# A graph layer with residual norm: column quarters on partition quarters, loads of whole rows issued by GpSimd, x kept on chip

## The chip, the cores and the metric

The kernel runs on one core of one Trainium2 chip. The metric is device time in microseconds (us). Most executions of one kernel agree within 0.3%. The kernel before was timed three times: 717.26, 719.33 and 719.58 us, median 719.33.

## The reference

```python
keep = (u >= 0.1)                         # u, x: 8192 x 64 float32
x_drop = x * keep / 0.9
agg = adj @ x_drop                        # adj: 8192 x 8192 float32, 268.4 MB
y = x + agg
out = (y - mean(y)) / sqrt(var(y) + 1e-5) # over the 64 columns of each row
```

Nothing in the kernels uses that most of adj is zero: every element is read from HBM once and multiplied.

## The kernel before

The product contracts over the columns of adj, and TensorE contracts over partitions, so adj has to lie on chip with its columns on the partitions. It comes from HBM with its rows on the partitions, and VectorE turns it in 32x32 blocks (`nc.vector.transpose`, L236). Such a turn moves nothing between the four partition quarters: after it, each quarter of 32 partitions holds the same columns, for another 32 rows of each tile of 128.

**Tiling.** 4 groups of 2048 rows by 8 chunks of 1024 columns, 32 chunks in all (`n = g * C + c`). A chunk comes in two halves of 4 MB, each 128 partitions x 8 rows x 1024 columns, in runs of 4096 bytes (L166); the last two chunks come in pieces of 2 MB (L171). The ring `adj_in` has 3 slots of 4 MB. A turn covers 128 x 2048 elements, 8 for a chunk, 256 in all. A matmul has 32 partitions of contraction, 64 columns of x as weights and 512 rows of adj moving: 4 partition quarters times 2 output halves of 64 partitions make 8 places in the array, each with its own sums (`acc`, 4 PSUM banks).

**x.** Since each partition quarter needs all columns' x, each chunk's masked x (L221) is copied to all four quarters by TensorE with a selection matrix (`spread_step`, L336), and ScalarE copies that from PSUM to `x_rep` (L193). This is done again for every chunk of every group. The residual x is loaded again for each group (L413).

**End of a group.** ScalarE copies the sums (L205), TensorE adds the two halves with `fold` and turns them back into rows (L372), VectorE adds the residual and takes statistics (L243 to L258, for the last group L282 to L294), GpSimd takes the root (L418, L436) and normalises, and the rows are stored.

**Order.** Each engine's program is a written order with semaphores. SyncE issues every adj load and waits until VectorE has turned the half that lay in the slot (`wait_free`). VectorE waits for each load (L231) and, from chunk 1 on, for TensorE's use of the quarter that it overwrites (L233). TensorE waits for each quarter's turns (L350).

Of the kernel before, what the change touches and what calls it, by code (L numbers as in the profile page):

```python
# [15 lines left out]
ALU = mybir.AluOpType  # L16
COPY = mybir.ActivationFunctionType.Copy

P = 128
Q = 4  # L20
B = 32
P_DROP = 0.1
# [3 lines left out]
def build(nc, x, adj, u, out):  # L26
    N, D = x.shape
    E = 2
    RE = 8
    G = 4  # L30
    ROWS = N // G
    TILES = ROWS // P
    KC = 1024
    C = N // KC
    CHUNKS = G * C
    BLOCKS = KC // (2 * B * E)
    CW = KC // (P * E)
    COLS = TILES * B
    HALVES = TILES // RE
    RING = 3  # L40
    SPAN = TILES * D
    TH = TILES // 2
    PIECE = CW * E * D
    STAGES = 4
    TURNS = Q * HALVES
    LC = CHUNKS - 1
    assert COLS == 512 and PIECE == 512 and SPAN == 2 * 512 and HALVES == 2 and TH == RE and BLOCKS == 2 * Q
# [9 lines left out]
    x_v = x.rearrange("(w p e) d -> p w (e d)", p=P, e=RE)  # L57
    out_v = out.rearrange("(w p e) d -> p w (e d)", p=P, e=RE)

    with ExitStack() as ctx:  # L60
# [8 lines left out]

        adj_in = sb("adj_in", [P, RING, RE, KC])  # L70
# [3 lines left out]
        sel = sb("sel", [P, P])  # L74
        fold = sb("fold", [P, D])
        sums = sb("sums", [P, TILES * P])

        x_in = sums[:, :].rearrange("p (i f) -> p i f", f=PIECE)
        h = sb("h", [P, SPAN])
        stats = sb("stats", [P, TILES, 6])  # L80
        mean_var = sb("mean_var", [P, TILES, 2])
        var_eps = sb("var_eps", [P, TILES])
        neg_half = sb("neg_half", [P, TILES])
        rstd = sb("rstd", [P, TILES])
        acc = [psum(f"acc{i}", [P, 512]) for i in range(Q)]
        spread = [psum(f"spread{i}", [P, 512]) for i in range(Q)]
        agg = spread[0:2]

        adj_loaded = [sem(f"adj_loaded{i}") for i in range(RING)]
        x_loaded = [sem(f"x_loaded{i}") for i in range(C)]  # L90
        h_loaded = sem("h_loaded")
# [39 lines left out]
        def turn_order(n):  # L131
            return PIECE_ORDER if n >= LC - 1 else HALF_ORDER if n == LC - 2 else TURN_ORDER

# [353 lines left out]
```

## Time and profile before

| what | value |
|---|---|
| median of 3 runs | 719.33 us (717.26 to 719.58) |
| the profiled execution, its own time | 717.6 us |
| its span (first to last instruction) | 715.5 us |
| DMA, mean over the span | 278.00 MB, 389 GB/s |
| VectorE busy | 594.7 us, 83% |
| TensorE busy | 550.2 us, 77% |
| ScalarE, GpSimd busy | 75.3 us, 42.8 us |

The page gives the busy time of each engine, the span in 40 slices, the DMA queues, the chain that ended last, and groups of like instructions (count, busy time, mean ns of one, idle time before them and what ended it). q1 holds the DMAs that SyncE issues, q10 those of ScalarE, q0 those of GpSimd. In the slices a digit is a tenth of busy share. "PEclk" is the granted TensorE clock, 1.00 for full speed (2.4 GHz).

### The profile page before, as it was taken

The numbers are of one execution on the slowest core, as the hardware profiler recorded it, in microseconds if no ns is written. First come the engines' busy times: TensorE is split into PE (matmuls) and PEld (weight loads), VectorE is DVE, ScalarE is ACT, GpSimd is POOL, SyncE is SP. The second block draws the span as 40 slices with busy tenths as digits, with TensorE's granted clock in tenths as the row PEclk, the third lists the DMA queues.
The fourth block names the chain that finished last, engine by engine and source line by source line (L and its number), as shares of the span: only waits on it lengthen the run. The fifth ranks groups of instructions, "written<-read, shape, count | busy, mean of one in ns | idle before, by whom it ended". The sixth has DMA issues, their size and how long they took to land.

```text
span 715.5 us, 18464 instructions
## 1 busy us (share of the span) xinstructions
PE 550.2 (77%) x8704; PEld 213.9 (30%) x8704; DVE 594.7 (83%) x415; ACT 75.3 (11%) x145; POOL 42.8 (6%) x48
## 2 busy tenths in 40 slices
PE   1196687987779798686878977787777988877974
PEld 0032223333224233232224333222232432323333
DVE  0496888898888989887879998887987898999886
ACT  1101111001121100111120111111012111001101
POOL 4001000000000000040000000021000000004002
PEclk9998899999999989898998999899898999989997
DMA  9999999999999999999999999999999999999970
GB/s 325 386 387 396 409 408 409 408 408 409 406 404 408 401 400 409 403 393 411 408 408 405 402 405 409 405 405 399 409 407 406 398 405 408 409 404 373 389 278 32
DMA packets 75163, 278.00 MB, mean 389 GB/s; under 512 B 1488, under 2 KB 3536, under 8 KB 75088
## 3 DMA queue, kind: packets, MB, share of 16 engines
q1 hardware_dynamic: 70864, 268.70, 95.0%
q0 software_dynamic: 1968, 6.82, 2.7%
q8 instruction: 68, 1.11, 0.6%
q10 hardware_dynamic: 2256, 1.31, 0.6%
q14 instruction: 7, 0.06, 0.0%
HBM read 274.73 MB, written 2.10 MB: 387 GB/s over the span
## 4 chain that ended last, share of the span: by engine, by line
DMA 66%; DVE 13%; PE 11%; issue 9%; DVEq 0%; ACTq 0%
DMA adj_in<-adj 62%; DVE adj_t L236 12%; PE acc L344 9%; DMA x_drop<-u 4%; PE spread L372 1%; PE spread L344 1%; DVE stats L286 0%; PE acc L372 0%; DVEq L233 0%; DVE mean_var L289 0%; DVE h L282 0%; DVE h L294 0%; DVE x_drop L221 0%; DVEq L60 0%; ACTq L147 0%
## 5 line engine op out<-in xcount | busy, mean ns | idle before, releaser
L236 DVE STREAM_TRANSPOSE adj_t<-adj_in 128x2048 f32<-128x2048 f32 x256 | 567.4, 2278 | 92.7 <-DMA adj_in<-adj 82.3
L344 PE MATMUL acc<-adj_t,x_rep 32*64 32x512 f32 (+1 forms) x8192 | 495.6, 638 | 127.1 <-DVE adj_t L236 127.1
L344 PEld LDWEIGHTS acc<-adj_t,x_rep 32*64 32x64 f32 x8192 | 186.1, 143 | 433.7 <-issue 269.1
L193 ACT ACTIVATE x_rep<-spread 128x512 f32<-128x512 f32 x128 | 66.2, 606 | 542.6 <-PE spread L336 542.6
L336 PE MATMUL spread<-x_drop,sel 32*128 32x512 f32 x256 | 38.4, 671 | 28.2 <-DVE x_drop L221 28.2
L418 POOL TENSOR_TENSOR rstd<-var_eps,neg_half 128x16 f32<-128x16 f32 x3 | 8.8, 2931 | 554.7 <-DVE var_eps L258 554.7
L336 PEld LDWEIGHTS spread<-x_drop,sel 32*128 32x128 f32 x256 | 10.4, 190 | 54.2 <-DVE x_drop L221 30.6
L221 DVE SCALAR_TENSOR_TENSOR x_drop<-x_drop,sums 128x512 f32<-128x512 f32 x8 | 5.3, 660 | 22.2 <-DMA x_drop<-u 22.2
L205 ACT ACTIVATE sums<-acc 128x512 f32<-128x512 f32 x16 | 8.3, 602 | 79.4 <-PE acc L344 50.9
L372 PEld LDWEIGHTS spread<-fold,sums 128*128 128x128 f32 x96 | 10.9, 192 | 2.4 <-issue 2.4
L372 PE MATMUL spread<-fold,sums 128*128 128x64 f32 x96 | 11.4, 276 | 0.0
L147 POOL DMA_DIRECT2D sums<-x x6 | 4.7, 784 | 41.3 <-DVE x_drop L221 40.6
L436 POOL TENSOR_TENSOR rstd<-var_eps,neg_half 128x4 f32<-128x4 f32 (+1 forms) x3 | 4.0, 1349 | 45.2 <-DVE var_eps L291 45.2
L249 DVE BATCH_NORM_STATS2 stats<-h 128x6 f32<-128x64 f32 x48 | 6.4, 206 | 0.0
L424 POOL TENSOR_TENSOR h<-h,rstd 128x1024 f32<-128x1024 f32 x3 | 5.7, 1904 | 0.4
L420 POOL TENSOR_TENSOR h<-h,mean_var 128x1024 f32<-128x1024 f32 x3 | 5.7, 1903 | 0.0
L148 POOL DMA_DIRECT2D x_drop<-u x6 | 4.5, 751 | 0.0
L413 POOL DMA_DIRECT2D h<-x x4 | 2.9, 724 | 25.2 <-DMA out<-h 25.2
L243 DVE SCALAR_TENSOR_TENSOR h<-spread,h 128x512 f32<-128x512 f32 x6 | 3.8, 667 | 0.0
L344 PE MATMUL spread<-adj_t,x_rep 32*64 32x256 f32 x128 | 3.8, 377 | 0.0
L372 PE MATMUL acc<-fold,sums 128*128 128x64 f32 x32 | 3.8, 276 | 0.0
L372 PEld LDWEIGHTS acc<-fold,sums 128*128 128x128 f32 x32 | 3.6, 192 | 0.4 <-issue 0.4
(23 smaller groups left out, 24.9 us busy)
## 6 DMA issues: line engine op xcount, KB each, us to landing
adj_in<-adj SPq DMA_DIRECT2D x60, 4096.0 KB, 18.7
adj_in<-adj SPq DMA_DIRECT2D x8, 2048.0 KB, 17.3
h<-x POOLq DMA_DIRECT2D x4, 512.0 KB, 8.2
sums<-x POOLq DMA_DIRECT2D x6, 256.0 KB, 6.7
x_drop<-u POOLq DMA_DIRECT2D x6, 256.0 KB, 7.7
out<-h POOLq DMA_DIRECT2D x3, 512.0 KB, 8.9
sums<-x ACTq DMA_DIRECT2D x2, 256.0 KB, 12.2
x_drop<-u ACTq DMA_DIRECT2D x2, 256.0 KB, 20.0
```

The costliest lines, as they stand in the source:

```text
L147: eng.dma_start(x_in[:, i % STAGES, :].rearrange("p (w f) -> p w f", w=CW), x_k[i]).then_inc(x_loaded[i], 16)
L193: nc.scalar.activation(x_rep[:, s % 2, q, :], spread[q][:, :], COPY).then_inc(spread_copied, 1)
L205: nc.scalar.activation(dst, acc[q][:, :].rearrange("f (n r) -> f n r", r=B), COPY).then_inc(sums_copied, 1)
L221: nc.vector.scalar_tensor_tensor(out=x_drop[:, i, :], in0=x_drop[:, i, :], scalar=P_DROP, in1=x_in[:, i % STAGES, :], op0=ALU.is_ge, op1=A ...
L236: nc.vector.transpose(dst[:, i], src[:, q // E, q % E]).then_inc(turned, 1)
L249: nc.vector.bn_stats(out=stats[:, n, :], in_=h[:, n * D:(n + 1) * D]).then_inc(stats_ready, 1)
L336: last = nc.tensor.matmul(spread[q][:, :], sel[part, :], x_drop[part, s % C, :], start=True, stop=True)
L344: return nc.tensor.matmul(bank[r][half * D:(half + 1) * D, dst_cols], x_rep[part, (g * C + c) % 2, kq, col:col + D], adj_t[part, q, k * CO ...
L372: last = nc.tensor.matmul(dst[:, k * D:(k + 1) * D], sums[:, n * P:(n + 1) * P], fold[:, :], start=True, stop=True)
L418: nc.gpsimd.tensor_tensor(rstd[:, :], var_eps[:, :], neg_half[:, :], ALU.pow).then_inc(rstd_ready, 1)
L420: nc.gpsimd.tensor_tensor(h_rows, h_rows, mean_var[:, :, 0:1].broadcast_to([P, TILES, D]), ALU.subtract).then_inc(centred, 1)
L424: nc.gpsimd.tensor_tensor(h_rows, h_rows, rstd[:, :].rearrange("p (n d) -> p n d", d=1).broadcast_to([P, TILES, D]), ALU.mult).then_inc(ro ...
```

## The change

The kernel is rewritten around another layout. The elements computed and the arithmetic on them stay (the order of additions differs).

- **Layout.** The four partition quarters hold the four quarters of the columns. A slab (`m`, `n`) is 32 whole rows of adj: partition 32w + r holds row r's columns 2048w to 2048w + 2047, one run of 8192 bytes. After the turn, the 128 partitions hold 128 different columns, and one matmul contracts over all 128.
- **Loads of adj.** 252 slabs of 1 MB and the last 4 cut in three pieces each (`LAST_CUTS`: half, quarter, quarter), all issued by GpSimd, into a ring of 12 slots of 1 MB. The source pattern of a load is 4 column quarters x 32 rows x 2048 elements; the target is 128 partitions x 2048. The first waits for the third load of x.
- **Groups.** 64 groups of 128 rows, 4 slabs each. A group is turned into one of two halves of `adj_t`, contracted with 64 matmuls of 128 partitions x 64 columns x 128 rows that alternate between the upper and lower 64 output partitions, copied by ScalarE (128 x 128) and folded by one matmul during the next group.
- **x.** Loaded once, in 512-byte runs, on 32 partitions per load: x by SyncE, u by ScalarE. `x_sb` stays and is the residual. There is no spread, no `x_rep`, no second load of x.
- **Ends.** Statistics by parts of 8 groups, the last 8 groups in parts of 4, 3 and 1. Stores in 512-byte runs, one DMA per partition quarter, issued by ScalarE (the last ones also by SyncE).

```diff
-    adj_v = adj.rearrange("(g i p e) k -> g i p e k", i=HALVES, p=P, e=RE)
...
-    x_k = x.rearrange("(c w p e) d -> c p w (e d)", w=CW, p=P, e=E)
-    u_k = u.rearrange("(c w p e) d -> c p w (e d)", w=CW, p=P, e=E)
...
+    W = N // Q
+    BANDS = W // (B * E)
+    GROUPS = N // P
+    BLOCKS = W // B
+    SLABS = GROUPS * Q
+    RING = 12
+    PART = 8
+    XJ = 4
+    PIECES = BANDS // XJ
+    LG = GROUPS - 1
...
+    adj_v = adj.rearrange("(n j r e) (w c) -> j e n w r c", n=Q, r=B, e=E, w=Q)
+    x_v = x.rearrange("(n j s e) d -> n s j (e d)", n=Q, s=B, e=E)
+    u_v = u.rearrange("(n j s e) d -> n s j (e d)", n=Q, s=B, e=E)
+    out_v = out.rearrange("(n j s e) d -> n s j (e d)", n=Q, s=B, e=E)
+
+    PARTS = tuple((t * PART, (t + 1) * PART) for t in range(GROUPS // PART - 1)) + (
+        (LG - 7, LG - 3), (LG - 3, LG), (LG, LG + 1))
+    POOL_PARTS = len(PARTS) - 2
+
+    LAST_CUTS = ((0, W // 2), (W // 2, 3 * W // 4), (3 * W // 4, W))
...
-        adj_t = sb("adj_t", [P, Q, BLOCKS * COLS])
-        x_drop = sb("x_drop", [P, C, PIECE])
-        x_rep = sb("x_rep", [P, 2, Q, PIECE])
...
+        adj_in = sb("adj_in", [P, RING, W])
+        adj_t = sb("adj_t", [P, 2, BLOCKS * P])
+        x_sb = sb("x_sb", [P, BLOCKS * D])
+        x_drop = sb("x_drop", [P, BLOCKS * D])
+        sums = sb("sums", [P, 2, P])
...
+        def load_x(eng, n):
+            eng.dma_start(x_sb[n * B:(n + 1) * B, :].rearrange("p (j f) -> p j f", f=E * D), x_v[n]).then_inc(x_loaded[n], 16)
+
+        def load_u(eng, n):
+            eng.dma_start(x_drop[n * B:(n + 1) * B, :].rearrange("p (j f) -> p j f", f=E * D), u_v[n]).then_inc(u_loaded[n], 16)
+
+        def store_rows(eng, n, j, bands, done):
+
+            lo = cols_of(2 * j).start
+            eng.dma_start(out_v[n][:, j:j + bands, :],
+                          h[n * B:(n + 1) * B, lo:lo + bands * E * D].rearrange("p (j f) -> p j f", f=E * D)).then_inc(done, 16)
...
-                        sp.dma_start(adj_in[:, m % RING, :, :], adj_v[g, i, :, :, c * KC:(c + 1) * KC]).then_inc(adj_loaded[m % RING], 16)
...
+            for n in (0, 1, 2, 3):
+                load_x(sp, n)
+            sp.wait_ge(last_rows, 4)
+            for n in (0, 1):
+                store_rows(sp, n, LG // E, 1, last_stored)
+            sp.wait_ge(last_stored, 4 * 16)
...
-                for q in range(Q):
-                    nc.scalar.activation(x_rep[:, s % 2, q, :], spread[q][:, :], COPY).then_inc(spread_copied, 1)
...
+            def copy_sums(m):
+                act.wait_ge(group_used, m + 1)
+                if m >= 2:
+                    act.wait_ge(folded, m - 1)
+                nc.scalar.activation(sums[:, m % 2, :], acc[m % 2][:, 0:P], COPY).then_inc(sums_copied, 1)
...
+            for n in (2, 3, 0, 1):
+                load_u(act, n)
+            for m in range(GROUPS):
+                copy_sums(m)
+                if m % PART == 5 and m > PART:
+                    store_part(m // PART - 1)
+            store_part(POOL_PARTS - 1)
...
-                src = adj_in[:, slot, :, :].rearrange("p n (a k s e) -> p a e n k s", k=BLOCKS, s=B, e=E)
-                dst = adj_t[:, q, :].rearrange("p (k i n r) -> p i n k r", k=BLOCKS, i=HALVES, n=TH, r=B)
-                nc.vector.transpose(dst[:, i], src[:, q // E, q % E]).then_inc(turned, 1)
...
+            def turn(m, n, lo=0, hi=W):
+                src = adj_in[:, (m * Q + n) % RING, lo:hi].rearrange("p (j s e) -> p e j s", s=B, e=E)
+                dst = adj_t[:, m % 2, :].rearrange("p (j e n r) -> p n e j r", e=E, n=Q, r=B)
+                nc.vector.transpose(dst[:, n, :, lo // (B * E):hi // (B * E)], src).then_inc(turned, 1)
...
+                bank = agg[t % 2][:, 0:(hi - lo) * D]
+                nc.vector.scalar_tensor_tensor(out=h[:, part_cols(t)], in0=bank, scalar=1.0 / (1.0 - P_DROP),
+                                               in1=x_sb[:, lo * D:hi * D], op0=ALU.mult, op1=ALU.add).then_inc(h_ready, 1)
...
+            def normalise_last(t):
+                dve.wait_ge(rstd_ready, t + 1)
+                for m in range(*PARTS[t]):
+                    k = m % (2 * PART)
+                    nc.vector.tensor_scalar(h[:, cols_of(m)], h[:, cols_of(m)], mean_var[:, k, 0:1], rstd[:, k:k + 1],
+                                            ALU.subtract, ALU.mult).then_inc(last_rows, 1)
...
+                    i = m * Q + n
+                    dve.wait_ge(adj_loaded[i % RING], (i // RING + 1) * 16)
+                    if n == 0 and m >= 2:
+                        dve.wait_ge(group_used, m - 1)
+                    turn(m, n)
+            dve.wait_ge(group_used, LG - 1)
+            for a, (lo, hi) in enumerate(LAST_CUTS):
+                for n in range(Q):
+                    dve.wait_ge(last_loaded[a][n], 16)
+                    turn(LG, n, lo, hi)
+            for t in (POOL_PARTS, POOL_PARTS + 1):
+                add_residual(t)
+                row_stats(t, *PARTS[t])
+                aggregate_stats(t)
+                add_eps(t)
+                normalise_last(t)
...
-                    last = nc.tensor.matmul(spread[q][:, :], sel[part, :], x_drop[part, s % C, :], start=True, stop=True)
...
-                return nc.tensor.matmul(bank[r][half * D:(half + 1) * D, dst_cols],
-                                        x_rep[part, (g * C + c) % 2, kq, col:col + D],
-                                        adj_t[part, q, k * COLS:(k + 1) * COLS][:, cols], start=start, stop=stop)
...
+                return nc.tensor.matmul(acc[m % 2][half * D:(half + 1) * D, 0:P], x_drop[:, k * D:(k + 1) * D],
+                                        adj_t[:, m % 2, k * P:(k + 1) * P], start=start, stop=stop)
...
+            def contract(m):
+                pe.wait_ge(turned, (m + 1) * Q)
+                if m >= 2:
+                    pe.wait_ge(sums_copied, m - 1)
                 for k in range(BLOCKS):
+                    if m == 0 and k % (XJ * E) == 0:
+                        pe.wait_ge(x_dropped, k // (XJ * E) + 1)
+                    if m > 0 and k == BLOCKS // 4:
+                        fold_group(m - 1)
+                    last = product(m, k, k < 2, k >= BLOCKS - 2)
+                last.then_inc(group_used, 1)
+
+            for m in range(LG):
+                contract(m)
+            pe.wait_ge(sums_copied, LG - 1)
+            for a, (lo, hi) in enumerate(LAST_CUTS):
+                pe.wait_ge(turned, LG * Q + (a + 1) * Q)
+                for k in range(lo // B, hi // B):
+                    if k == BLOCKS // 4:
+                        fold_group(LG - 1)
+                    last = product(LG, k, k < 2, k >= BLOCKS - 2)
+            last.then_inc(group_used, 1)
+            fold_group(LG)
...
-            def load_residual(g):
-                pool.dma_start(h[:, :].rearrange("p (w f) -> p w f", f=RE * D),
-                               x_v[:, g * HALVES:(g + 1) * HALVES, :]).then_inc(h_loaded, 16)
...
+            pool.wait_ge(x_loaded[2], 16)
+            for m in range(LG):
+                for n in range(Q):
+                    i = m * Q + n
+                    if i >= RING:
+                        pool.wait_ge(turned, i - RING + 1)
+                    pool.dma_start(adj_in[:, i % RING, :], adj_v[m // E, m % E, n]).then_inc(adj_loaded[i % RING], 16)
+                t = (m - PART - 7) // PART
+                if t >= 0 and m == t * PART + PART + 7:
+                    normalise(t)
+            for a, (lo, hi) in enumerate(LAST_CUTS):
+                for n in range(Q):
+                    i = LG * Q + n
+                    if a == 0:
+                        pool.wait_ge(turned, i - RING + 1)
+                    pool.dma_start(adj_in[:, i % RING, lo:hi], adj_v[LG // E, LG % E, n][:, :, lo:hi]).then_inc(last_loaded[a][n], 16)
+            normalise(POOL_PARTS - 2)
+            normalise(POOL_PARTS - 1)
+            for t in (POOL_PARTS, POOL_PARTS + 1):
+                root(t)
```

How the instructions stand on the engines around the change. First TensorE, from its start, in the kernel before (x8 and the like count Matmul calls, each of which is two MATMUL and two LDWEIGHTS in the trace; `spread` and `x_rep` are the copies of x):

```order
1 L336 MATMUL spread<-x_drop,sel 128x512 x8
2 L344 MATMUL acc<-adj_t,x_rep 64x512 x128
3 L336 MATMUL spread<-x_drop,sel 128x512 x4
4 L344 MATMUL acc<-adj_t,x_rep 64x512 x128
5 L336 MATMUL spread<-x_drop,sel 128x512 x4
```

and in the changed kernel (L267 is `product`, L278 `fold_group`):

```order
1 L267 MATMUL acc<-adj_t,x_drop 64x128 x80
2 L278 MATMUL agg<-fold,sums 128x64
3 L267 MATMUL acc<-adj_t,x_drop 64x128 x64
4 L278 MATMUL agg<-fold,sums 128x64
5 L267 MATMUL acc<-adj_t,x_drop 64x128 x64
```

The number of matmuls stays at 4096, each with a quarter of the moving rows and four times the contraction; one fold now stands in each group, a quarter of the way into the next.

GpSimd in the changed kernel, from its constants on, with what each instruction waits for (SyncE, which issued all adj loads before, now issues 4 loads of x and 2 stores):

```order
10 L329 AFFINE_SELECT fold<-fold 128x64 [waits const_step]
11 L338 DMA adj_in<-adj 128x1x2048 [waits x_loaded2]
12 L338 DMA adj_in<-adj 128x1x2048 x11
13 L338 DMA adj_in<-adj 128x1x2048 [waits turned] x52
14 L309 TENSOR_TENSOR rstd<-var_eps,neg_half 128x8 [waits var_ready]
15 L316 TENSOR_TENSOR h<-h,mean_var 128x512
16 L320 TENSOR_TENSOR h<-h,rstd 128x512 [waits centred,rstd_ready]
17 L338 DMA adj_in<-adj 128x1x2048 [waits turned] x32
```

The adj loads have moved into the queue of the engine that also normalises rows: six times three such operations stand between the loads, and the loads behind them wait for them.

## Rows read from the trace of the kernel before

**Rows 1.** The page: DMA queues (packets, MB, share of 16 engines), the last chain.

```profile
q1 hardware_dynamic: 70864, 268.70, 95.0%
q0 software_dynamic: 1968, 6.82, 2.7%
q8 instruction: 68, 1.11, 0.6%
q10 hardware_dynamic: 2256, 1.31, 0.6%
DMA 66%; DVE 13%; PE 11%; issue 9%; DVEq 0%; ACTq 0%
```

**Rows 2.** Stretches: busy us and count by engine, PEclk, DMA share, GB/s.

```profile
0.00:20.00 20.00, 2.09 (x8) 0.52 (x8) 1.57 (x2) 3.35 (x5) 7.79 (x22) 1.00 0.93 331
...
100.00:200.00 100.00, 80.59 (x1272) 30.66 (x1280) 86.79 (x41) 10.32 (x20) 0.00 (x0) 0.91 1.02 408
...
387.20:390.80 3.60, 3.60 (x32) 3.55 (x32) 3.60 (x2) 0.00 (x0) 0.00 (x0) 1.00 1.04 416
```

**Rows 3.** The waits, over the whole span: total us, times, longest.

```profile
DVE adj_t L236 <- DMA adj_in<-adj: 82.3, 36, 5.2
DVE adj_t L236 <- PE acc L344: 10.3, 9, 3.1
```

**Rows 4.** Groups of instructions by line and shape, over the span.

```profile
L236 DVE STREAM_TRANSPOSE adj_t<-adj_in 128x2048 f32<-128x2048 f32 x256 | 567.4, 2278 | 92.7 <-DMA adj_in<-adj 82.3 <-PE acc L344 10.3
...
L243 DVE SCALAR_TENSOR_TENSOR h<-spread,h 128x512 f32<-128x512 f32 x6 | 3.8, 667 | 0.0
```

**Rows 5.** The start in order of time: start us, us, engine, line.

```profile
14.01 0.69 DVE L221 SCALAR_TENSOR_TENSOR x_drop<-x_drop,sums 128x512 f32<-128x512 f32 x1 [14.01 <-DMA x_drop<-u]
...
19.12 2.31 DVE L236 STREAM_TRANSPOSE adj_t<-adj_in 128x2048 f32<-128x2048 f32 x1 [4.42 <-DMA adj_in<-adj]
```

**Rows 6.** TensorE, weights and turns, in order of time from 640 us.

```profile
638.66 6.66 DVE L236 STREAM_TRANSPOSE adj_t<-adj_in 128x2048 f32<-128x2048 f32 x3
...
660.48 0.18 PEld L344 LDWEIGHTS acc<-adj_t,x_rep 32*64 32x64 f32 x8 [0.25 <-issue]
...
660.90 0.18 PEld L344 LDWEIGHTS acc<-adj_t,x_rep 32*64 32x64 f32 x8 [0.25 <-issue]
...
701.76 3.65 PEld L372 LDWEIGHTS acc<-fold,sums 128*128 128x128 f32 x32 [0.39 <-issue]
```

**Rows 7.** The last 21 us in order of time.

```profile
695.29 4.51 DVE L236 STREAM_TRANSPOSE adj_t<-adj_in 128x2048 f32<-128x2048 f32 x2 [0.68 <-DMA adj_in<-adj]
...
705.74 0.64 DVE L289 BATCH_NORM_AGGREGATE mean_var<-stats 128x2 f32<-128x6 f32 x8
...
706.95 0.60 DVE L286 BATCH_NORM_STATS2 stats<-h 128x6 f32<-128x64 f32 x4
...
709.83 1.38 POOL L436 TENSOR_TENSOR rstd<-var_eps,neg_half 128x4 f32<-128x4 f32 x1 [0.51 <-DVE var_eps L291]
...
712.62 0.35 SPq L143 DMA_DIRECT2D out<-h  x1
```

**Rows 8.** DMA issues: KB each, us to landing; GpSimd's time to issue one.

```profile
adj_in<-adj SPq DMA_DIRECT2D x60, 4096.0 KB, 18.7
...
out<-h SPq DMA_DIRECT2D x1, 256.0 KB, 2.5
...
L148 POOL DMA_DIRECT2D x_drop<-u x6 | 4.5, 751 | 0.0
...
L424 POOL TENSOR_TENSOR h<-h,rstd 128x1024 f32<-128x1024 f32 x3 | 5.7, 1904 | 0.4
```

**Rows 9.** More groups: the last root on GpSimd, the last residual, ScalarE's copy.

```profile
L205 ACT ACTIVATE sums<-acc 128x512 f32<-128x512 f32 x16 | 8.3, 602 | 79.4 <-PE acc L344 50.9 <-issue 28.5
...
L436 POOL TENSOR_TENSOR rstd<-var_eps,neg_half 128x4 f32<-128x4 f32 x2 | 2.4, 1192 | 0.5 <-DVE var_eps L291 0.5
...
L282 DVE SCALAR_TENSOR_TENSOR h<-acc,h 128x256 f32<-128x256 f32 x2 | 0.8, 418 | 0.0
```

More of the change, by code:

```diff
@@ L217, in _ @@
+            act.wait_ge(last_rows, 3)
+            for n in range(Q):
+                store_rows(act, n, LG // E - 1, 1, ahead_stored)
+            act.wait_ge(last_rows, 4)
+            for n in (2, 3):
+                store_rows(act, n, LG // E, 1, last_stored)
+            act.wait_ge(last_stored, 4 * 16)
+            act.wait_ge(ahead_stored, Q * 16)
+            for b in range(2):
+                act.wait_ge(out_stored[b], POOL_PARTS // 2 * Q * 16)
         @block.vector
@@ L306, in _ @@
-            for q in range(Q):
-                dve.wait_ge(sums_copied, (G - 1) * Q + q + 1)
-                dst = sums[:, :].rearrange("f (n q r) -> f q n r", q=Q, r=B)[:, q, TH:TILES]
-                nc.vector.tensor_tensor(dst, spread[q][:, 0:COLS // 2].rearrange("f (n r) -> f n r", r=B), dst,
-                                        ALU.add).then_inc(last_added, 1)
-            dve.wait_ge(h_loaded, G * 16)
-            for part in range(len(LAST_PARTS)):
-                last_rows_part(part)
@@ L361, in contract_last @@
-            def contract_last(q, i):
-                pe.wait_ge(turned, turns(LC, q, i))
-                for k in range(BLOCKS):
-                    for r in range(Q):
-                        last = product(spread if i else acc, G - 1, C - 1, q, k, r, slice(0, COLS // 2),
-                                       slice(i * COLS // 2, (i + 1) * COLS // 2),
-                                       i == 1 and q == E and k < 2, q == Q - 1 and k >= BLOCKS - 2)
-                last.then_inc(last_used, 1)
@@ L370, in fold_tiles @@
-            def fold_tiles(dst, tiles, done):
-                for k, n in enumerate(tiles):
-                    last = nc.tensor.matmul(dst[:, k * D:(k + 1) * D], sums[:, n * P:(n + 1) * P], fold[:, :], start=True, stop=True)
-                last.then_inc(done, 1)
-            def fold_group(g):
-                pe.wait_ge(const_ready, 3)
-                pe.wait_ge(sums_copied, (g + 1) * Q)
-                pe.wait_ge(spread_copied, ((g + 1) * C + 2) * Q)
-                for b in range(2):
-                    fold_tiles(agg[b], range(b * TH, (b + 1) * TH), agg_ready)
@@ L428, in store, with root @@
[L428 to L436 removed]
+            def root(t):
+                tiles = part_tiles(t)
+                pool.wait_ge(var_ready, t + 1)
+                nc.gpsimd.tensor_tensor(rstd[:, tiles], var_eps[:, tiles], neg_half[:, tiles], ALU.pow).then_inc(rstd_ready, 1)
@@ new lines, in _ @@
+            for a, (lo, hi) in enumerate(LAST_CUTS):
+                for n in range(Q):
+                    i = LG * Q + n
[5 more added lines that the diff above has]
+            for t in (POOL_PARTS, POOL_PARTS + 1):
+                root(t)
```

406 lines of the change are left out of this document (109 added, 297 removed).

## The prediction

> **What bounds the kernel now.** I read the page's DMA queues first. SyncE's queue takes 95.0% of the 16 engines' span, and the four large queues together 98.9%; DMA is 66% of the chain that ended last [rows 1]. In a steady stretch the DMA share is 1.02 at 408 GB/s, against 0.93 and 331 GB/s in the first 20 us [rows 2]. Then the waits: VectorE waited 82.3 us for adj loads and 10.3 us for TensorE [rows 3]. VectorE is the nearest other bound: 256 turns keep it busy 567.4 us [rows 4]. So the time is a saturated DMA stream up to the last load, and then a tail in which DMA does nothing: VectorE takes up the last piece at 695.29 us, and the span ends at 715.5. That is 20.2 us. The reader should keep these two parts apart, for the change works on both.
>
> The sum is made against the profiled execution: 717.6 us, 2.1 us of it outside the span. The median of the runs shown is 719.33, 1.7 above.
>
> **Loads of adj: runs of 8192 bytes for 4096.** The same 268.4 MB go in 32768 runs instead of 65536. Two queues of the trace give a price per run. On q1, 95.0% of 715.5 us on 16 engines over 70864 packets is 153.5 ns for 3792 bytes on average. On q10, 0.6% over 2256 packets is 30.4 ns for 581 bytes [rows 1]. A line through both is 38.3 ns for 1000 bytes and 8.1 ns for the packet. By it a run of 4096 bytes takes 165 ns and one of 8192 takes 322 ns: 676 us of DMA before, 659.5 after, 16 us less. No row shows a packet of 8192 bytes, and none shows adj loaded by GpSimd. The low end is the best rate of any stretch, 416 GB/s [rows 2], which is 645 us. The high end is the price of GpSimd's own queue: q0 took 2.7% for 6.82 MB [rows 1], 2.83 us for a MB, which would be 760 us. I take 659.5, since most bytes of rows 1 lie on that line and q0's bytes were small loads among others; 760 is kept as a rival.
>
> **x, u, stores.** Before, x and u come once and x a second time as residual; q0 and q10 together take 3.3% of the span, 23.6 us [rows 1]. After, 8192 packets of 512 bytes for x and u, at 27.7 ns on that line, are 14.2 us, and 4096 of the stores 7.1 us: 21.3 in all, 2 us less. Instruction fetch (q8, 4.3 us) is left as it is. With rounding the sum of DMA work falls from 707.9 to 685: 23 us.
>
> **The start.** VectorE must now mask all of x (8 operations of 0.69 us) before its first turn, and the first adj load waits for the third load of x. The first turn stood at 19.12 us [rows 5]; it will stand at about 25. This costs the DMA stream nothing as long as x and u fill it meanwhile, and the ring takes 12 MB ahead as before. Then VectorE has to be able to follow: 256 turns at 2.22 (three in 6.66 [rows 6]) are 568 us, and 64 times the statistics at 0.15 and 0.08 [rows 7] and ten residual operations of up to 0.67 [rows 4] are 21. From 25 us on that ends at 614, against a last load at 672. So VectorE has 58 us to spare. I assume that a turn costs the same in the new pattern, since it has as many elements with the same step of 2; it could rise by 10% before it decides.
>
> **TensorE.** A place in the array gives 512 moving columns in 0.42 us: eight matmuls start 0.42 us apart from the next eight [rows 6]. 128 columns are then 105 ns. A group has 128 of them in the trace (each Matmul is two), two side by side (lower and upper 64 outputs): 6.7 us. Weights: 32 loads of 128 columns with their matmuls take 3.65 us, 114 ns each [rows 6], so 64 columns about 57 ns, 7.3 us a group, beside the matmuls. A group's loads take 10.5 us (672/64). At the granted clock of 0.91 [rows 2] TensorE needs 8.0 us of them, and the fold within a group some 0.3. It stays hidden. The spread matmuls and ScalarE's copies disappear, hidden before and worth nothing now.
>
> **GpSimd.** An issue took 751 ns, and a normalising operation over 1024 columns 1904 ns [rows 8], so four loads are 3 us in 10.5, and a part's three operations some 4 us, once in eight groups. Behind them adj loads are queued, and VectorE waits for those; 12 slabs of lead are 31 us, which covers it.
>
> **The tail.** After the last quarter-width slabs land: 4 turns of 0.56 (a quarter of 2.22), 2.2 us; then VectorE's part of 3 tiles, 0.42 + 0.45 + 0.24 + 0.2, the root on GpSimd 1.2 [rows 9] and three short operations of 0.2, 3.1 us together, in which TensorE's last 32 matmuls (1.7), the copy (under 0.6 [rows 9]) and the fold are hidden; then the last tile the same way, 0.3 + 0.15 + 0.08 + 0.2 + 1.2 + 0.2 = 2.1; the store 2.5 [rows 8]; handoffs some 1. That is 11 us instead of 20.2. Before, half of a 2 MB piece in four rows of turns, 128 matmuls, 16 folds and whole tiles of statistics stood there [rows 7].
>
> **Sum.** 717.6 - 23 (DMA) - 9.2 (tail) = 685.4. Forecast 685 us, with its own range from 668 (adj at 416 GB/s, 14 us less) to 702 (no gain from longer runs, 16 more).
>
> **Rival 1, slower: the loads get in each other's way.** Before, the pattern on both sides of a load began with a long dimension. Now the source begins with the 4 column quarters, and the partitions are filled in 32s. If a load is no longer spread over all engines in a way in which each writes where no other does, runs wait for each other. It decides from 4.9% on: 32 us of gain over 659.5. If a run took 1.2 times as long, the time is 685 + 132 = 817; if two always met, twice as long, 1345. For it: the order of the pattern, and a margin of only 5%. Against it: with 12 loads in flight engines can drift apart.
>
> The Trainium skill, "DMA: Bandwidth & Descriptors", section "Why a DMA increments its semaphore by 16 and not by 1", says that a transfer is cut over the largest number of engines up to 16 that divides the slowest dimension of both patterns, and that on GpSimd's path these are consecutive engines from a rotating start. By that rule a load here runs on 4 engines, four loads at a time are needed to fill 16, and the same loads from SyncE would always sit on the same 4. "SBUF — State Buffer", section "Door 1: The DMA port swizzle", adds that partitions p and p + 32 share a port, which is this rival's collision. No row of the kernel before shows either.
>
> **Rival 2, slower: GpSimd's queue keeps its price.** 2.83 us a MB is 760 us for adj, 100.5 more: 786. For it: it is the only row on that queue. Against it: those 6.82 MB were loads of 256 and 512 KB with runs of 512 and 2048 bytes.
>
> **Rival 3, slower: TensorE becomes the bound.** If the two halves of the outputs do not run side by side, a group is 128 x 105 ns = 13.4 us: 64 of them 860, with start and tail 893. Against it: eight matmuls at once, on two output halves, are what rows 6 show.
>
> **Rival 4, even: a stretch of 3 to 6%** of the adj runs eats the gain: 705 to 725.
>
> **Chances.** Forecast 0.52. Better than 668: 0.06. Rival 1 0.18, rival 2 0.12, rival 3 0.04, rival 4 0.08 (half of it within 0.3% of no change, which is about what a measurement can tell; 0.03 faster, 0.01 slower). Faster 0.61, same 0.04, slower 0.35. The range goes from 660, below the better case, to 810, above rival 2: outside are 0.01 below and 0.18 above, the larger stretches of rival 1 and rival 3.
>
> **What would show it.** Right: the queue of GpSimd with 268 MB at about 95% of the span and 410 to 420 GB/s in a steady stretch; VectorE waits for adj loads by more than 40 us; its first turn near 25 us; 11 us from the last turn's start to the end; TensorE 7 to 8 us a group. Wrong: a DMA share near 1 with fewer GB/s, or packets of twice the time, is rival 1; packets of 4096 bytes on q0 near 180 ns is rival 2; VectorE waiting for `group_used` is rival 3. A turn much over 2278 ns would void the VectorE step.

## The result: 3.15 times the time, at a full DMA share

| what | before | after |
|---|---|---|
| median of 4 runs | 719.25 us (717.26 to 719.58) | 2290.93 us (2254.17 to 2582.59) |
| ratio, after over before | | 3.152 (95%: 3.123 to 3.182) |
| the profiled execution, its span | 717.6, 715.5 | 2254.2, 2252.1 |

The ratio leaves out the two slowest executions of after, at 2303.98 and 2582.59 us. The forecast was 685 us, in a range of 660 to 810. The time is far above both.

The page of the changed kernel: VectorE, DMA share and GB/s in 40 slices, GpSimd's DMA queue, VectorE's turns and GpSimd's issues with the idle time before them, and at the end the time from issue to landing.

```profile
span 2252.1 us, 17720 instructions
...
DVE  0111111112211122113122223223333343344445
...
DMA  9999999999999999999999999999999999999997
GB/s 129 74 76 78 82 79 78 79 80 81 85 89 92 92 91 95 98 99 103 106 109 116 114 127 121 124 135 147 150 152 153 162 168 178 180 200 204 208 218 158
...
q0 software_dynamic: 137344, 268.86, 100.5%
...
L185 DVE STREAM_TRANSPOSE adj_t<-adj_in 128x2048 f32<-128x2048 f32 (+2 forms) x264 | 578.7, 2227 | 1623.7 <-DMA adj_in<-adj 1623.3
...
L338 POOL DMA_DIRECT2D adj_in<-adj x252 | 169.3, 672 | 1975.1 <-DVE adj_t L185 1962.3
...
adj_in<-adj POOLq DMA_DIRECT2D x252, 1024.0 KB, 98.2
```

The queue carries the same 268 MB as [rows 1] had on q1, and its packets take all of the 16 engines' time, but for over three times as long. VectorE waits 1623 us for adj, against 82.3 in [rows 3]. Its whole turns cost what they did in [rows 4], 2.29 us for 2.28 (the 2227 ns of the line above mixes in 12 shorter ones). GpSimd issues a load in 0.67 us and waits 1962 us for free slots, so it is never late. The engines of the DMA are busy and move little: that is the first sign named for rival 1.

The GB/s line holds a second fact that no rival had. The rate begins at 74 and climbs, with small dips, to 218. A fixed price for each run can't do that.

The stretches of the same trace: width; PE, PEld, DVE, ACT and POOL busy; PEclk, DMA share, GB/s.

```profile
40.00:100.00 60.00, 9.46 (x128) 9.22 (x128) 8.89 (x4) 0.28 (x1) 2.68 (x4) 0.97 1.04 74
...
300.00:700.00 400.00, 78.75 (x1040) 73.71 (x1040) 65.65 (x47) 2.22 (x8) 19.44 (x30) 0.59 1.03 83
...
1800.00:2200.00 400.00, 174.64 (x2340) 163.12 (x2340) 170.75 (x119) 4.99 (x18) 64.89 (x89) 0.72 1.03 193
```

A run's time follows from two columns: 8192 bytes x 16 engines x DMA share / rate (in a stretch in which adj is nearly all that moves). That is 1.84 us at 40 to 100 us, 1.63 at 300 to 700 us, 0.70 near the end. The forecast had 0.322. All sizes of a run below are worked out in this way.

A load here also has many more packets: q0 has 137344, where 256 loads have 32768 runs of 8192 bytes. Those under 512 bytes are 104832 on the page of after and 4992 where the same queue loads 128 rows (e1, below). They carry nearly nothing (0.4 MB: 268.86 against 268.45), and they are not what costs the time: e4 below has as many of them at 1409.0 us, and in m3 the loads that SyncE issues come almost without them and take as long as GpSimd's.

### The profile page after: what moved, and what is told of

It reads as the page before. It is cut to its first block, busy times and chain, and to the rows that moved or that the text cites. A ratio compares the mean times of both kernels' runs of the same rounds, so it can differ in the third digit from the quotient of the medians.

```text
span 2252.1 us, 17720 instructions
## 1 busy us (share of the span) xinstructions
PE 620.3 (28%) x8320; PEld 581.0 (26%) x8320; DVE 601.8 (27%) x424; ACT 19.0 (1%) x65; POOL 207.9 (9%) x298
## 2 busy tenths in 40 slices
DMA packets 150472, 276.27 MB, mean 123 GB/s; under 512 B 104832, under 2 KB 117120, under 8 KB 118144
## 3 DMA queue, kind: packets, MB, share of 16 engines
q0 software_dynamic: 137344, 268.86, 100.5%
## 4 chain that ended last, share of the span: by engine, by line
another core or an unknown queue 71%; DVE 22%; issue 4%; DMA 3%; POOL 0%; ACTq 0%; POOLq 0%; DVEq 0%
DVE adj_t L185 21%; DMA adj_in<-adj 2%; DMA x_drop<-u 1%; DVE stats L199 0%; DVE x_drop L179 0%; POOL adj_in L347 0%; DVE h L193 0%; DVE mean_var L206 0%; ACTq L120 0%; POOL rstd L309 0%; POOLq L52 0%; DVE var_eps L211 0%; DVE h L217 0%; DVEq L249 0%
## 5 line engine op out<-in xcount | busy, mean ns | idle before, releaser
L267 PE MATMUL acc<-adj_t,x_drop 128*64 128x128 f32 x8192 | 591.9, 314 | 1626.1 <-DVE adj_t L185 1626.1
L185 DVE STREAM_TRANSPOSE adj_t<-adj_in 128x2048 f32<-128x2048 f32 (+2 forms) x264 | 578.7, 2227 | 1623.7 <-DMA adj_in<-adj 1623.3
L267 PEld LDWEIGHTS acc<-adj_t,x_drop 128*64 128x64 f32 x8192 | 554.1, 162 | 1647.0 <-DVE adj_t L185 1641.1
L338 POOL DMA_DIRECT2D adj_in<-adj x252 | 169.3, 672 | 1975.1 <-DVE adj_t L185 1962.3
L278 PE MATMUL agg<-fold,sums 128*128 128x64 f32 x128 | 37.2, 385 | 0.5 <-ACT sums L145 0.5
L145 ACT ACTIVATE sums<-acc 128x128 f32<-128x128 f32 x64 | 17.7, 277 | 2219.6 <-PE acc L267 2219.6
L278 PEld LDWEIGHTS agg<-fold,sums 128*128 128x128 f32 x128 | 26.8, 262 | 18.8 <-issue 18.8
L309 POOL TENSOR_TENSOR rstd<-var_eps,neg_half 128x8 f32<-128x8 f32 (+3 forms) x10 | 14.1, 1408 | 47.0 <-DVE var_eps L211 46.9
L347 POOL DMA_DIRECT2D adj_in<-adj x12 | 8.0, 675 | 16.4 <-DVE adj_t L185 16.4
L320 POOL TENSOR_TENSOR h<-h,rstd 128x512 f32<-128x512 f32 (+1 forms) x8 | 7.9, 988 | 1.2
L316 POOL TENSOR_TENSOR h<-h,mean_var 128x512 f32<-128x512 f32 (+1 forms) x8 | 7.9, 985 | 0.0
```

The lines of the kernel that those rows point to most:

```text
L145: nc.scalar.activation(sums[:, m % 2, :], acc[m % 2][:, 0:P], COPY).then_inc(sums_copied, 1)
L185: nc.vector.transpose(dst[:, n, :, lo // (B * E):hi // (B * E)], src).then_inc(turned, 1)
L267: return nc.tensor.matmul(acc[m % 2][half * D:(half + 1) * D, 0:P], x_drop[:, k * D:(k + 1) * D], adj_t[:, m % 2, k * P:(k + 1) * P], star ...
L278: nc.tensor.matmul(agg[t % 2][:, k * D:(k + 1) * D], sums[:, m % 2, :], fold[:, :], start=True, stop=True).then_inc(folded, 1)
L309: nc.gpsimd.tensor_tensor(rstd[:, tiles], var_eps[:, tiles], neg_half[:, tiles], ALU.pow).then_inc(rstd_ready, 1)
L316: nc.gpsimd.tensor_tensor(rows, rows, mean_var[:, tiles, 0:1].broadcast_to([P, hi - lo, D]), ALU.subtract).then_inc(centred, 1)
```

## The experiments

The rivals: the distance of the source's rows, GpSimd's queue, the size of the runs, and the other steps of the forecast. Each kernel ran once. Two runs of kernels with such loads can differ by as much as the executions of after in the table, 15%; smaller differences between them are not taken as shown.

### m1_shapes: loads alone, by shape

No product. GpSimd issues loads one after another, then with four in flight.

```python
low[0:64, :]      <- k4[i, 0:2]   # 512 KB, two quarters, one load at a time
middle[32:96, :]  <- k4[i, 0:2]   # the same on partitions 32 to 95
full[:, :]        <- k4[i]        # the slab of after, one load at a time
rows[:, :]        <- k16[i]       # 128 rows of one column quarter
full_four, rows_four              # the last two, four in flight
quarter[0:32, :]  <- k4[i, 0]     # 256 KB, 32 partitions, one load at a time
```

> No product is computed: the kernel loads parts of adj with GpSimd in seven ways, one after the other, and then copies x to out. Theory A (shape and place: a load whose source begins with the column quarters is carried by few engines, and two engines that write partitions 32 apart hold each other up): 64 partitions 0 to 63 take about 21 us a load, the same bytes to partitions 32 to 95 about 10 us; all 128 in column quarters, one at a time, about 21 us; 128 rows of one column quarter about 3 to 5 us; four column-quarter loads in flight, over 10 us a load; four loads of 128 rows in flight, 2.6 us a load. Theory B (source rows far apart in HBM): the rows here are near each other, so the two 64-partition loads take the same time and column quarters cost no more than 128 rows. Theory C (GpSimd's queue or runs of 8192 bytes are slow by themselves): four loads of 128 rows in flight take 6 to 9 us each.

The issues of this kernel: KB each, median us to landing.

```profile
full_four<-adj POOLq DMA_DIRECT2D x24, 1024.0 KB, 23.2
rows_four<-adj POOLq DMA_DIRECT2D x24, 1024.0 KB, 9.7
full<-adj POOLq DMA_DIRECT2D x6, 1024.0 KB, 18.5
rows<-adj POOLq DMA_DIRECT2D x6, 1024.0 KB, 5.0
low<-adj POOLq DMA_DIRECT2D x6, 512.0 KB, 17.7
middle<-adj POOLq DMA_DIRECT2D x6, 512.0 KB, 12.8
```

The same MB takes 18.5 us as a slab and 5.0 as 128 rows. The 512 KB load is the clean pair: same source, same size, 17.7 us on partitions 0 to 63 and 12.8 on 32 to 95. At two engines, 32 runs of 0.315 us each are 10.1 us, which with some 2.7 around them is the 12.8. In the first case the engines stand at p and p + 32, and it costs 4.9 us more. The seventh kind, 32 partitions alone, landed in 3.4 us.

The slabs with four in flight, GpSimd's issues (start us, us, count, idle time before); each is the first of a round of four:

```profile
331.71 2.72 POOL L79 DMA_DIRECT2D full_four<-adj  x4 [4.70 <-DMA rows<-adj]
380.04 0.67 POOL L79 DMA_DIRECT2D full_four<-adj  x1 [45.61 <-DMA full_four<-adj]
407.55 0.67 POOL L79 DMA_DIRECT2D full_four<-adj  x1 [20.72 <-DMA full_four<-adj]
431.91 0.67 POOL L79 DMA_DIRECT2D full_four<-adj  x1 [14.00 <-DMA full_four<-adj]
455.28 0.67 POOL L79 DMA_DIRECT2D full_four<-adj  x1 [12.68 <-DMA full_four<-adj]
478.62 0.67 POOL L79 DMA_DIRECT2D full_four<-adj  x1 [12.52 <-DMA full_four<-adj]
```

The first four are issued 0.67 us apart, and the next can be issued at 380.04, when the first has landed: 48 us, over twice what one alone takes, or 12 us for each load. But this lasts two rounds. From 407.55 on a round takes 24 to 23 us, under 6 us for each load, where over 10 had been expected: with four in flight, each issued when one has landed, the loads part by themselves within 80 us. After, which keeps 12 queued, needs 2 ms for that.

### e1_rows128: the same kernel with loads of 128 rows

```diff
-    adj_v = adj.rearrange("(n j r e) (w c) -> j e n w r c", n=Q, r=B, e=E, w=Q)
+    adj_v = adj.rearrange("(g p) (w c) -> g w p c", p=P, w=Q)
```

A slab is 128 rows of one column quarter instead of 32 rows of all four; bytes, runs of 8192 bytes, ring, queue and all engine work stay. The sums are then not those of the reference.

> The changed kernel, but a slab is 128 rows of one column quarter instead of 32 rows of four: same bytes, same run length, same queue and engine work. What is summed is not the reference's product. A: DMA runs at 410 to 420 GB/s, about 685 us. B: faster than 2254 too, since rows are nearer, 700 to 1500. C: stays at about 2250 us.

687.4 us, beside 717.7 for before. Its page, then the stretch from 100 to 600 us in the columns above, then VectorE's waits.

```profile
GB/s 239 410 420 421 420 419 420 419 420 421 420 421 419 421 419 422 418 422 419 419 423 421 419 418 421 422 418 419 421 422 420 420 420 420 421 420 421 417 294 36
...
q0 software_dynamic: 37504, 268.45, 94.2%
...
100.00:600.00 500.00, 410.39 (x6370) 384.10 (x6370) 462.03 (x305) 13.60 (x50) 126.76 (x215) 0.93 1.01 420
...
DVE adj_t L185 <- DMA adj_in<-adj: 44.5, 173, 1.5
```

A run takes 0.315 us on GpSimd's queue. One line of the change, the order in which the load's partitions take their source, is worth 1567 us (2254.2 - 687.4). The rest of the rewritten kernel comes to what the forecast's sum said, if not in every term (below).

### e2_near_rows: the source's rows next to each other

```diff
-    adj_v = adj.rearrange("(n j r e) (w c) -> j e n w r c", n=Q, r=B, e=E, w=Q)
+    adj_v = adj.rearrange("(s r) (w c) -> s w r c", r=B, w=Q)
```

The 32 rows of a slab are neighbours in HBM, one contiguous MB; the pattern still begins with the four quarters. Sums as in e1.

> The changed kernel, but a slab is 32 neighbouring rows (1 MB in one piece) and slabs follow one another in HBM; pattern of the load, engines and partitions as in the changed kernel. The rows of x no longer fit them, so the output is not the reference's. A: no change, 2000 to 2400 us. B: about 700 us. C: no change.

2336.1 us at 118 GB/s, q0 at 100.6%. With the source gathered in one MB it is no faster than after, whose slab steps over one row in two. The distance in HBM is not the cause.

### e3_quarters: four loads of 32 partitions

Each slab is loaded by four DMAs of 256 KB, one for each partition quarter; quarters 0 and 1 by SyncE, 2 and 3 by GpSimd. The sums are the reference's.

```diff
-                    pool.dma_start(adj_in[:, i % RING, :], adj_v[m // E, m % E, n])...
+                    for w in quarters:
+                        eng.dma_start(adj_in[w * B:(w + 1) * B, i % RING, :], adj_v[m // E, m % E, n, w])...
```

> The changed kernel with each slab loaded as four loads of 32 partitions (one column quarter each), quarters 0 and 1 by SyncE and 2 and 3 by GpSimd. A: a load of 32 partitions has the same long dimension on both sides, so all engines carry it, but they write one half of the places at a time: from 700 us (the two queues complement each other) to 1330 (every run twice as long). B: no change, about 2250. C: about half of 2250 or more, since half of the bytes stay on GpSimd's queue.

1046.8 us. The DMA share is 1.02 at 268 GB/s between 100 and 600 us, so a run takes 0.50 us. That rules out theory B, which expected no change, and with e6 below theory C. Theory A has it like this: each load begins with 32 rows and goes over 16 engines, but they stand on 32 partitions, which are 8 places, two engines at each. If all 16 are at one such load at a time, 268 GB/s over 8 places are 33.5 at a place. No run shows whether they are, as the two queues may also be served side by side.

### m2_in_step: how many may walk together

No product. Loads of 512 KB to partitions 32 to 95, two engines each and never at p and p + 32. One, two, four and eight in flight; then eight whose issues are 2.06 us apart (a GpSimd operation stands between them).

> No product is computed. Loads of 64 partitions (32 to 95, 2 quarters x 32 rows, 512 KB) by GpSimd, the kind that took 12.8 us alone, with 1, 2, 4 and 8 in flight, and then 8 in flight with about 1.7 us between the first issues instead of 0.7. Theory A (engines walk through the partitions in the same order and those at the same place share it): with 8 in flight a load takes 40 us or more from issue to landing, and the spaced ones clearly less, down to 15 us. Rival theory D (the cost is only that of two engines 32 partitions apart, whatever the start): 8 in flight take about 13 us a load, spaced or not. Rival theory E (many open loads of few engines cost in themselves): 8 in flight take over 30 us, spaced or not.

GpSimd's issues at the change from four to eight in flight, and the last stretch's start: start us, us, count, idle time before.

```profile
318.49 0.65 POOL L67 DMA_DIRECT2D flight<-adj  x1 [1.46 <-DMA flight<-adj]
332.36 4.58 POOL L69 DMA_DIRECT2D flight<-adj  x7 [13.22 <-DMA flight<-adj]
360.66 1.30 POOL L69 DMA_DIRECT2D flight<-adj  x2 [23.72 <-issue]
```

Up to four in flight a load lands in 13 to 15 us, nearly as alone, though the first four issues are only some 0.65 us apart. In the next stretch seven loads are issued from 332.36 on, and the eighth only at 360.66, after 23.72 us in which the profile shows nothing that GpSimd waited for. So seven are in flight on 14 engines. They land after 27.7 to 38.3 us, median 37.9, where theory A had 40 or more. With 2.06 us between the issues (from 414.49) the first lands after 15.4 us, and theories D and E, for which the spacing makes no difference, fall. With so many in flight the distance in time decides. It is not the whole rule: four at 0.65 us go nearly free, for which theory A has no reason.

### e4_staggered: only the first three issues set apart

```diff
                     pool.dma_start(adj_in[:, i % RING, :], adj_v[m // E, m % E, n])...
+                    if i < 3:
+                        space()      # two GpSimd operations, one after the other
```

After, with some 4 us behind each of the first three loads. Nothing else differs; all later loads are issued as in after.

> The changed kernel, with two short GpSimd operations (about 4 us) after each of the first three adj loads, nothing else. A: the four sets of engines start at different places and keep the distance, so the rate is 200 to 265 GB/s from the start and the time 1050 to 1500 us. D and E: no change, 2200 to 2600 us.

1409.0 us, 845 less than after's 2254.2, for some 12 us of waiting at the start. The GB/s line of its page:

```profile
GB/s 192 196 199 202 204 216 213 209 210 224 225 209 209 211 217 202 183 180 194 199 187 166 169 172 185 185 176 180 201 205 185 184 189 215 230 204 202 211 218 98
```

It starts at 192 and stays between 166 and 230, where after stood at 74 from the second slice on and took 2 ms to come to 218. So the slow start is a state of the engines relative to each other, and not a property of the load. No step of the prediction had such a state. The upper level is about the same in both. By the theory, four loads at four parts of their walk stand at 8 of the 16 places, two engines at each; no run shows the places themselves.

### e5_sync_loads: the slabs of after, issued by SyncE

```diff
+                    sp.dma_start(adj_in[:, i % RING, :], adj_v[m // E, m % E, n])...
-                    pool.dma_start(adj_in[:, i % RING, :], adj_v[m // E, m % E, n])...
```

> The changed kernel with its adj loads issued by SyncE instead of GpSimd, same patterns. If on SyncE's queue a load of 4 quarters always sits on the same 4 engines, DMA moves 60 to 105 GB/s all the time, 2600 to 4500 us, at a DMA share near 0.25. If SyncE spreads such a load over all engines: 690 to 1100 us.

2568.9 us, a little under the 2600 to 4500 that I gave, and with a share near the 0.25. Queues, and the stretch from 100 to 600 us (columns as above).

```profile
q1 hardware_dynamic: 39104, 270.57, 25.3%
...
100.00:600.00 500.00, 126.26 (x1690) 118.16 (x1690) 120.00 (x69) 3.60 (x13) 3.72 (x3) 0.63 0.26 107
```

A quarter of the DMA's time is in use: as much as 4 engines of 16, at 26.8 GB/s each. A run takes 0.32 us, as in e1. So a load of this shape has 4 engines, and from SyncE the remaining 12 stay idle, however many loads are queued. The rule of the Trainium skill that the prediction named under rival 1 ("DMA: Bandwidth & Descriptors", "Why a DMA increments its semaphore by 16 and not by 1") said this; the share of 0.26 agrees with its 4 of 16, and after's share of 1.03 with its rotating start on GpSimd. It also shows what sharing does not need to cost: the four engines of one queue, two over the places of the other two, went at full speed here. They had many loads queued behind each other and may have fallen out of step, which no run shows directly; m3 shows the same loads one at a time, which do stretch.

### e6_rows128_sync: 128 rows, issued by SyncE

e1's pattern with e5's queue. Sums as in e1.

> The kernel with slabs of 128 rows of one column quarter (not the reference's sums), which took 687 us from GpSimd, now issued by SyncE. If the queue makes no difference: 680 to 695 us, 420 GB/s. If GpSimd's queue costs something: faster than 680.

686.1 us, 420 GB/s between 100 and 600 us, q1 at 95.8%. GpSimd's queue costs nothing: 687.4 against 686.1. Rival 2 is out.

### m3_places: which partitions share

No product; each load is issued when the one before has landed. The last three kinds are issued by SyncE.

```python
near[0:4]         <- 4 engines, 8 rows each     # partitions 0, 1, 2, 3
apart[0:16:4]     <- the same bytes             # partitions 0, 4, 8, 12
near[0:64:32]     <- 2 engines, 8 rows each     # partitions 0, 32
apart[0:128:64]   <- 2 engines                  # partitions 0, 64
near[0:128:32]    <- 4 engines                  # partitions 0, 32, 64, 96
```

> No product; only loads, each issued after the one before has landed, in runs of 8192 bytes. GpSimd first, 6 each: (1) partitions 0 to 3, 8 rows each (256 KB); (2) partitions 0, 4, 8, 12, 8 rows each; (3) partitions 0 and 32, 8 rows each (128 KB); (4) partitions 0 and 64; (5) partitions 0, 32, 64, 96 (256 KB). Then SyncE, 6 each: partitions 0-63 with two column quarters (512 KB), partitions 32-95 with two, all 128 with four (1 MB). Theory A (a place, four neighbouring partitions and those 32 further, takes about 35 GB/s): (1) 32 runs over one place, 262 KB / 35 GB/s = 7.5 us and about 2 us around them; (2) 8 runs one after another, 8 x 0.33 = 2.6 us and the 2; (3) 16 runs over one place, 3.7 us and the 2; (4) 2.6 and the 2; (5) two places of 16 runs each, 3.7 and the 2. SyncE's loads: 17.7 for partitions 0-63 and 12.8 for 32-95, as GpSimd's did, unless its engines don't stay in step. Theory B (what counts is that two engines stand 32 partitions apart, and neighbours don't matter): (1) and (2) alike at 4.6, (3) above (4). Theory C (it is the source, one row for several engines): (1) and (2) alike, (3) and (4) alike.

The time from one issue to the next: for each kind of load the first of its issues and the next.

```profile
1.38 0.72 POOL L53 DMA_DIRECT2D near<-adj  x1 [0.93 <-PEq L31]
13.47 0.58 POOL L53 DMA_DIRECT2D near<-adj  x1 [11.37 <-DMA near<-adj]
...
72.59 0.58 POOL L57 DMA_DIRECT2D apart<-adj  x1 [11.17 <-DMA near<-adj]
77.98 0.58 POOL L57 DMA_DIRECT2D apart<-adj  x1 [4.81 <-DMA apart<-adj]
...
105.81 0.56 POOL L61 DMA_DIRECT2D near<-adj  x1 [5.00 <-DMA apart<-adj]
113.32 0.56 POOL L61 DMA_DIRECT2D near<-adj  x1 [6.94 <-DMA near<-adj]
...
151.04 0.55 POOL L65 DMA_DIRECT2D apart<-adj  x1 [7.35 <-DMA near<-adj]
156.41 0.55 POOL L65 DMA_DIRECT2D apart<-adj  x1 [4.83 <-DMA apart<-adj]
```

To landing (medians): 11.6 us for partitions 0 to 3, 5.3 for 0, 4, 8, 12; 7.2 for 0 and 32, 5.1 for 0 and 64; 7.5 for 0, 32, 64, 96. The same bytes on the same number of engines take 6.3 us more on four neighbours and 2.1 more at a distance of 32. Theory A stands in kind and theories B and C fall. Its size was off: I had 9.5 us for the first, by 35 GB/s at a place. With 8 x 0.315 = 2.5 us for runs that share nothing, 2.8 us of the 5.3 lie around them; then the first is 262 KB in 8.8 us, 30 GB/s, and the third 131 KB in 4.4, 30 again. The difference of the two, which needs no such allowance, says the same: 131 KB more at one place take 4.4 us more.

SyncE's 12 loads of 512 KB come every 18.4 us on partitions 0 to 63 (six from 229.62 to 339.75) and every 12.5 on 32 to 95: as GpSimd's did. Sharing costs the same on both queues.

The Trainium skill, "SBUF — State Buffer", "Door 1: The DMA port swizzle", has the partitions of one port as four neighbours and the four at +32, with +64 on another port. The two pairs of kinds agree with it: 11.6 against 5.3, 7.2 against 5.1.

### e7_quarters_mixed: e3 with the quarters dealt otherwise

```diff
-            load_adj(sp, (0, 1), ...)
+            load_adj(sp, (0, 2), ...)
-            load_adj(pool, (2, 3), ...)
+            load_adj(pool, (1, 3), ...)
```

> As e3, four loads of 32 partitions for each slab, but partition quarters 0 and 2 are loaded by SyncE and 1 and 3 by GpSimd (e3 had 0 and 1, 2 and 3). Theory A (16 engines over the 8 places of one quarter of 32 partitions, two engines at each place, about 33 GB/s a place; quarters 0 and 1 share their places): two queues that are at quarters 0 and 1, or 2 and 3, at the same time stay at 250 to 280 GB/s, 1000 to 1100 us; if they are at quarters of different pairs, the places are twice as many and it comes to 350 GB/s or more, under 800 us. Theory D (loads of 256 KB are too small for the queues, whatever the partitions): 1047 us as e3.

1187.0 us at 233 GB/s over the span: slower than e3's 1046.8, below the 250 to 280 that I gave, and not the gain that was possible. The dealing is all that differs: in e3 SyncE fills quarters 0 and 1, which share their places, and GpSimd 2 and 3; in e7 each queue fills one of either pair, and nothing keeps the two queues from the same places. A run takes 0.58 us between 100 and 600 us (1.02 at 231 GB/s) for e3's 0.50. But each of the two ran once, and 1187.0 is 13% above 1046.8, within the 15% by which executions of after differ. So it is not shown that the dealing of the quarters matters, and theory D, that loads of 256 KB are too small for the queues whatever the partitions, stays open for e3 and e7. It has no bearing on after, whose loads are of 1 MB.

## Why the prediction was wrong, step by step

**What failed: the term for the loads of adj.** The prediction took 32768 runs of 322 ns, 659.5 us. The runs of after took 1.84 us at first and 0.70 near the end; the q0 share of 100.5% over 2252 us on 16 engines is 1.10 us for each of the 32768 (the small packets counted in). The line through q1 and q10 in [rows 1] was right about the size: 8192 bytes take 0.315 us in e1 and e6, where 0.322 was forecast. It was made from loads that moved 408 GB/s in a steady stretch, 25.5 for each engine, so with little or no waiting for each other, and was carried to a pattern for which it had no row. Both ends of the bound, 645 and 760 us, came from such loads too, so the range was blind in the one direction that mattered.

**Rival 1 named the mechanism and not its size.** It had the four column quarters outermost, p and p + 32 at one place, and the rule by which a slab has 4 engines. Its dearest case was two engines at a place all the time, 1345 us. That is about what e4 measures, 1409. Two steps were missing. Neighbours share as well (11.6 against 5.3 us in m3), so loads that follow each other closely share with each other and not only within themselves. And with 12 queued such loads stay together for long: GpSimd issues the first twelve between 14.58 and 22.72 us, 0.67 us apart, and the rate from 40 to 100 us is 74 GB/s. At 30 to 35 GB/s for a place (m3; m1's 18.5 us for a slab, less 2.7, is 33) that would be two to three places at work out of 16, which is an estimate. "With 12 loads in flight engines can drift apart" was my reason against it. They do drift, but over two milliseconds, and only up to 218 GB/s, half of the 420 without sharing; that two engines still meet there is the theory's reading.

**The chance was too low.** Rival 1 had 0.18 on the words "a margin of only 5%". With the rule that 4 engines carry a load and partitions 32 apart share, even a single slab alone must have two pairs of engines at one place each. That needed no state of the kernel and could have been seen as the likeliest case; m1's single slab (18.5 us for 1 MB, against 5.0) shows it in isolation.

**The other steps, read in e1**, where only the pattern of the load is changed:

- The start: first turn forecast at about 25 us, in e1 at 24.34. In after it stands at 75.49, behind the first slab.
- GpSimd's issue: 0.75 us taken, 0.53 in e1 and 0.67 in after. It was cover enough in both.
- TensorE: 8.0 us a group forecast, 506.2 / 64 = 7.9 in e1 (L267). Rival 3 is out.
- VectorE: turns 2.21 us in e1 (the first eight in a row take 17.66) for 2.22; it waited for adj 44.5 us, forecast over 40. It kept up with the stream, though with less to spare than forecast: its last 13 turns, from 660.17 on, follow each other without a wait.
- The tail: 11 us forecast from the last landing to the end. In after it is 2252.1 - 2241.29 = 10.8, from the end of VectorE's last wait for adj; two turns were left there and not the four of the forecast, so the 10.8 is in part luck.
- The DMA term: 16.5 us for the runs and 2.3 for x, u and stores are 18.8, and the prediction subtracts 23. It took the DMA work before from the measured shares and the work after from the line, and for q1 the line lies 3.7 us under the share. With 18.8 the forecast would have been 690.
- The sum: 687.4 in e1 for 685.4, and of this 2 us are two errors that partly cancel. The stream, at 420 GB/s, ended at 670 where 672 was forecast, with its last 10 us at half that rate. The forecast then had 32 matmuls of TensorE left, hidden beside VectorE; in e1 96 of them begin at 672.29 and take 5.46 us, and VectorE waits 3.1 us for what follows them. From the end of the stream to the end of the span it is 15.4 us for 11.

The end of e1: two stretches (PE, PEld, DVE, ACT, POOL busy, PEclk, DMA share, GB/s), then rows in order of time.

```profile
668.00:670.00 2.00, 2.00 (x42) 2.00 (x40) 2.00 (x5) 0.00 (x0) 0.00 (x0) 1.00 0.49 188
...
670.00:672.00 2.00, 2.00 (x39) 1.83 (x35) 1.73 (x3) 0.28 (x1) 0.00 (x0) 1.00 0.02 8
...
672.29 5.46 PE L267 MATMUL acc<-adj_t,x_drop 128*64 128x128 f32 x96
...
678.67 0.22 DVE L193 SCALAR_TENSOR_TENSOR h<-agg,x_sb 128x64 f32<-128x64 f32 x1 [3.11 <-PE agg L278]
```

**What stays open.** Why after's engines part over 2 ms, and at what distance in time two walks stop sharing, is not settled: e4 shows that the start decides the level, m1 that four in flight part within 80 us, and m2 that 2.06 us help, no more. Where each engine stands at a time was not observed: the places are inferred from times and rates. Nor did a run show how the 16 engines of a 128-row load divide the partitions; only that they do not meet for long. A version that beats both was not found: e1 and e6 are faster than before by 4%, but don't compute the reference, and their layout needs x in all four partition quarters again, a cost that is not in their times. Whether the kernel before gains from slabs with runs of 8192 bytes was not tried.

## What to carry to other kernels

Before a DMA's pattern is changed, write down the outermost dimension on both sides and, for each engine that it gives, which partitions it fills and in which order; a load that begins with a 4 and fills partitions in 32s has few engines, and they meet. A DMA share of 1 says only that engines hold packets: read it together with GB/s, and where the rate changed over the span at a constant share, as it did here, the engines were waiting for each other. A price for a run taken from another pattern holds only if the engines don't meet in the new one, and its range has to hold the case in which they do.

## What the runs showed of the hardware that I had not expected

- A place takes about 30 to 35 GB/s, estimated from m3 (30) and from m1's slab and its load on partitions 0 to 63 (33 and 35, less 2.7 us for each load). That is little more than the 26 GB/s of a single unhindered engine (420 / 16), so most of a second engine at a place is lost.
- Bunched loads lose far more than pairs of engines: 74 GB/s of 420, a factor of 5.7, and 12 us of spacing at the start bring back 845 us of the 1567.
- The same slabs keep a quarter of the DMA's time from SyncE (107 GB/s, share 0.26) and all of it from GpSimd (share 1.03). The 107 GB/s with a quarter of the engines is above what GpSimd's 16 reached in after from 56 to 1100 us (74 to 106).
- Four slabs in flight on GpSimd's queue, issued 0.67 us apart, need 48 us at first and 23 us a round from the third round on (m1).
